# Blur, groups and graded max pooling on eight cores: six blur banks handed to ScalarE, one output bank to VectorE, and TensorE kept busy ahead of two stages

## The chip, the cores and the metric

The kernel runs on all 8 cores of one Trainium2 chip. Every core runs the same program on its own share of the data and no core waits for another. A time is device microseconds of one launch, taken on the slowest core. The profile is of one execution; its times are microseconds from the start of a core's span.

## The reference, cut to what matters

Two residual steps on an image `x` of 2 x 256 x 128 x 128 fp32 numbers. `_gn` normalizes over 32 groups of 8 channels.

```python
x = x + blur(_gn(x))        # 4x4 taps [1,3,3,1]x[1,3,3,1]/64 on each channel, wrapped at the borders
v = _gn(x)
gap = mean(v, axis=(2, 3))
s = relu(relu(gap @ w1.T + b1) @ w2.T + b2)     # one score per channel
q = clip(floor(s), 0, 5)
pools = [max pool of v, k x k, for k in (1, 3, 5, 7, 9, 11, 13)]
x = x + (s - q) * pools[q + 1] + (q + 1 - s) * pools[q] + v
```

So a channel needs only two neighbouring pools, but which ones is known when the score is, and the score needs the second step's group statistics of all channels of the image.

## The kernel before, in words

A core owns 64 channels of one image. They lie on 128 partitions, left half of the columns on 64 and the mirrored right half on 64 others, so that `own` is 128 partitions x 65 columns x 128 rows. A **bank** is 4 columns (512 numbers of a partition, one PSUM bank); there are 17 blur banks, the last of one column. Stages:

1. Statistics. `own` is loaded in pieces (`XT_CUTS`), VectorE takes `bn_stats` of each 4 columns as they arrive, TensorE sums over a group (`own_mean`), ScalarE takes the root (`own_std`), VectorE its reciprocal `own_r`.
2. Blur and first pool. TensorE's `blur(n)` (L494) makes bank n as products of small pieces of a second copy of the input, `blur_in`, with a matrix of taps: 40 products of 64 columns of weights, each of which loads its weights first, written to one of four PSUM banks in turn (`CONV_RING`). That copy arrives in five loads (`XC_CUTS`, semaphores `xc_in`), and bank n needs tile n + 1 as well. VectorE's `add_blur(n)` (L720) computes `own = own + own_r * bank`. When the banks of a chunk of columns are there, it pools the chunk (six instructions, L747 to L767). The chunks (`CUTS`) end at columns 4, 16, 32, 48, 60 and 64, and a chunk needs one column more, so chunk 1 needs banks up to 4, chunk 2 up to 8, chunk 3 up to 12, chunk 4 up to 15 and chunk 5 bank 16.
3. Statistics of the other channels. For each of 24 groups g, ScalarE's `pack(g)` (L615) shifts a loaded region, TensorE's `pair_products(g)` (L508, 32 products) takes its products with itself, and ScalarE's `take_pairs(g)` (L621) takes them out and makes room for the load of region g + 5 (`load_region`, issued on ScalarE's queue). `pair_products(g)` waits for `pack(g)` and `take_pairs(g - 2)`. `WOVEN` says after which blur banks one is put into TensorE's program. ScalarE also squares `own` in 16 pieces (`square_own`, L628), two each after g = 2 to 9. In the end TensorE weighs the pairs (L551) and VectorE works out the score.
4. Pools of radius 2 to 6. Each takes the pool before and widens it: along the columns (L751) and along the rows (L769), chunk by chunk on VectorE, into `pool_odd` and `pool_even` (in `arena`) in turn. The pools of radius 1 to 4 are stored to DRAM as tables, the score is worked out between chunks of radius 5, and GpSimd gathers each channel's rows from the tables. VectorE waits for that issue (`issued`).
5. Output. 16 banks. Banks 0 to 7 are finished by TensorE: four diagonal products (L567 from `own`, radius 5, radius 6; L578 from what was gathered, `slot`), and ScalarE takes them out (L670). Banks 8 to 15 get the gathered part by TensorE and the rest by VectorE: two multiply-adds for each 8 columns (L926), and one addition from PSUM for each bank (L942). SyncE stores the parts.

The order on each engine is that in which the program is written; an engine that waits holds up all that stands behind on it.

## Time and profile before

| what | value |
|---|---|
| runs of the kernel | 206.78, 210.76, 215.47 us (median 210.76) |
| the profiled execution | 206.55 us |
| its span on the slowest core (core 0) | 204.7 us |
| spans of all cores | 200.6 to 204.7 us |
| busy on core 0 | VectorE 170.9 us (83%), PE 138.6 (68%), ScalarE 60.1 (29%), GpSimd 30.3 (15%) |
| moved by DMA | 56.71 MB, 277 GB/s over the span |

The profiled execution took 206.55 us, 1.85 us more than its longest span. Busy times are sums over the program; what bounds a stage is read from the rows further down. In a row of the timeline, `x40` are 40 records merged, the second number runs from the first one's start to the last one's end, and the bracket is the idle time before and what ended it ("issue": nothing that the profile shows).

### The profile page before, as it was taken

What the parts mean: (1) busy time and instruction counts of PE and PEld (TensorE: products, weight loads), DVE (VectorE), ACT (ScalarE), POOL (GpSimd) and SP (SyncE); (2) the same over time, 40 slices, a digit from 0 to 9 for tenths busy, and PEclk for the clock granted to TensorE, in tenths of its full rate; (3) what the DMA queues carried; (4) which work ended last, traced back from release to release, by engine and by line L of the source; (5) the groups of instructions that cost most, each with busy time, mean ns of one, the idle gap of its engine ahead of it and who ended that gap; (6) DMA issues with size and microseconds to landing.
All of it is one profiled execution on the core that took longest, in us unless ns stands there. A gap on an engine that the chain in (4) does not pass through costs nothing.

```text
span 204.7 us, 3811 instructions; the slowest of 8 cores (200.6 to 204.7 us)
## 1 busy us (share of the span) xinstructions
PE 138.6 (68%) x1576; PEld 107.7 (53%) x1576; DVE 170.9 (83%) x212; ACT 60.1 (29%) x120; POOL 30.3 (15%) x90
## 2 busy tenths in 40 slices
PE   0000189793999999849998355997201099999992
PEld 0000189692999999749997444862200044433330
DVE  0067725893999979999999999999999859999993
ACT  2000000002523689996742222600000240002800
POOL 3578898000000000000000000000000430000000
PEclk9999999997699999996999878799855569999999
DMA  0999999999949889997899999999950099998477
GB/s 2 305 344 304 241 234 226 231 233 293 400 190 284 290 288 270 326 307 262 213 294 339 311 303 411 381 360 347 376 234 5 6 310 331 333 303 371 205 294 321
DMA packets 11856, 56.71 MB, mean 277 GB/s; under 512 B 2056, under 2 KB 2940, under 8 KB 9316
## 3 DMA queue, kind: packets, MB, share of 16 engines
q1 hardware_dynamic: 8528, 35.15, 52.3%
q10 hardware_dynamic: 2736, 12.94, 21.1%
q0 software_dynamic: 576, 8.39, 12.1%
q8 instruction: 12, 0.20, 0.4%
q14 instruction: 4, 0.03, 0.1%
HBM read 35.17 MB, written 20.97 MB: 274 GB/s over the span
## 4 chain that ended last, share of the span: by engine, by line
PE 33%; DVE 32%; issue 16%; DMA 13%; SPq 4%; DVEq 0%
DMA arena<-in_own_c 13%; PE conv_ps L494 11%; DVE along L751 10%; DVE arena L769 6%; PE conv_ps L567 6%; DVE pool_odd L769 6%; PE pair_ps L508 4%; PE conv_ps L578 4%; PE pair_ps L567 3%; SPq L341 2%; PE pair_ps L578 2%; PE small_ps L567 1%; PE shift_ps L567 1%; SPq L338 1%; PE small_ps L578 1%
## 5 line engine op out<-in xcount | busy, mean ns | idle before, releaser
L508 PE MATMUL pair_ps<-arena 128*64 128x154 f32 x768 | 58.9, 312 | 9.9 <-ACT arena L621 9.9
L508 PEld LDWEIGHTS pair_ps<-arena 128*64 128x64 f32 x768 | 54.8, 143 | 12.3 <-ACT arena L615 11.9
L615 ACT ACTIVATE arena<-arena,neg_shift 128x1024 f32<-128x1024 f32 x24 | 28.6, 1191 | 33.5 <-DMA arena<-in_groups_x 32.5
L494 PE MATMUL conv_ps<-blur_mat,arena 116*64 116x104 f32 (+4 forms) x660 | 33.9, 271 | 5.5 <-issue 4.7
L494 PEld LDWEIGHTS conv_ps<-blur_mat,arena 116*64 116x64 f32 x660 | 33.0, 162 | 6.2 <-issue 5.3
L751 DVE TENSOR_TENSOR along<-pool_odd 128x512 f32<-128x512 f32 (+2 forms) x18 | 28.1, 1572 | 0.1
L769 DVE TENSOR_TENSOR arena<-along 128x512 f32<-128x512 f32 (+2 forms) x18 | 28.0, 1571 | 0.0
L470 POOL DMA_INDIRECT arena<-pool_tables,addr x4 | 4.0, 990 | 126.6 <-DVE addr L863 125.7
L720 DVE SCALAR_TENSOR_TENSOR own<-conv_ps,own_r,own 128x512 f32<-128x512 f32 (+1 forms) x17 | 11.7, 722 | 10.9 <-PE conv_ps L494 10.9
L751 DVE TENSOR_TENSOR along<-arena 128x512 f32<-128x512 f32 (+2 forms) x12 | 18.7, 1570 | 2.4 <-POOL idle L472 2.4
L769 DVE TENSOR_TENSOR pool_odd<-along 128x512 f32<-128x512 f32 (+2 forms) x12 | 18.7, 1570 | 0.0
L516 PE MATMUL small_ps<-own_mv,cst 128*128 128x1 f32 x2 | 0.6, 348 | 23.8 <-DVE own_mv L703 23.8
L701 DVE BATCH_NORM_STATS2 bn<-own 128x6 f32<-128x512 f32 x16 | 9.9, 681 | 6.8 <-DMA own<-in_own_t 6.8
L516 PEld LDWEIGHTS small_ps<-own_mv,cst 128*128 128x128 f32 x2 | 0.5, 310 | 23.8 <-issue 23.8
L628 ACT ACTIVATE shift_ps<-own,own_neg 128x512 f32<-128x512 f32 x16 | 11.1, 691 | 1.2 <-issue 0.3
L621 ACT COPY arena<-pair_ps 128x154 f32<-128x154 f32 x24 | 6.5, 275 | 14.8 <-PE pair_ps L508 14.8
L567 PE MATMUL conv_ps<-own,diag 128*128 128x512 f32 x8 | 5.8, 891 | 6.0 <-DVE diag_pair L888 6.0
L670 ACT ACTIVATE own<-conv_ps,own_add 128x512 f32<-128x512 f32 x4 | 2.7, 687 | 22.2 <-PE conv_ps L567 22.2
L578 PE MATMUL conv_ps<-arena,diag_pair 128*64 128x512 f32 x32 | 7.3, 598 | 0.0
L638 ACT ACTIVATE own_std<-small_ps,eps 128x1 f32<-128x1 f32 x1 | 0.3, 261 | 23.6 <-PE small_ps L516 23.6
L567 PEld LDWEIGHTS conv_ps<-own,diag 128*128 128x128 f32 x8 | 2.2, 294 | 8.9 <-DVE diag_pair L888 6.1
L551 PE MATMUL pair_ps<-arena,setup_tmp 128*117 128x468 f32 x16 | 6.7, 568 | 0.0
(169 smaller groups left out, 156.8 us busy)
## 6 DMA issues: line engine op xcount, KB each, us to landing
arena<-in_groups_x ACTq DMA_DIRECT2D x19, 665.0 KB, 7.4
pool_tables<-pool_odd SPq DMA_DIRECT2D x4, 1024.0 KB, 11.5
pool_tables<-arena SPq DMA_DIRECT2D x4, 1024.0 KB, 17.9
arena<-in_own_c SPq DMA_DIRECT2D x3, 1120.0 KB
arena<-in_groups_x SPq DMA_DIRECT2D x5, 665.0 KB, 35.4
own<-in_own_t SPq DMA_DIRECT2D x3, 1024.0 KB, 12.0
pool_tables<-pool_odd SPq DMA_DIRECT2D x4, 768.0 KB, 13.6
pool_tables<-arena SPq DMA_DIRECT2D x4, 768.0 KB, 18.5
```

The costliest lines, as they stand in the source:

```text
L494: mm = nc.tensor.matmul(dst[mine, first:outs, a:b], blur_in[:, n + ahead, r, mine], mat, start=(ahead == 0), stop=(ahead == 1 or outs == 1))
L508: mm = nc.tensor.matmul(dst[mine], packed[g % PACKS][:, n * PATCH:(n + 1) * PATCH], region[g % TILES][:, r:r + NR, c:c + NC], start=(turn ...
L551: mm = nc.tensor.matmul(pair_ps[part][0:3 * LAG_COLS, 0:LAG_GROUPS * LAG_COLS], lag_blocks[:, turn], pairs[:, some, a:b], start=(turn == 0 ...
L567: return nc.tensor.matmul(out_ps[bank_no % len(out_ps)][:], diag[:, term, :], src, start=start, stop=stop)
L578: mm = nc.tensor.matmul(out_ps[i % len(out_ps)][mine], diag_pair[:], slot[n][half][:, a * H:b * H], start=start, stop=stop)
L615: nc.scalar.activation(dst, src, ACT.Identity, bias=neg_shift[:, g:g + 1], accum_out=chan_sums[:, g:g + 1]).then_inc(pack_done, 1)
L621: nc.scalar.copy(pairs[:, g, 0:NEAR], pair_ps[g % 2][:, 0:NEAR]).then_inc(pairs_out, 1)
L628: nc.scalar.activation(squares, own[:, 1 + n * SQ:1 + (n + 1) * SQ], ACT.Square, bias=own_neg[:], accum_out=own_sq[:, n:n + 1]).then_inc(s ...
L701: ins = nc.vector.bn_stats(bn[:, n], flat[:, n * BN:(n + 1) * BN])
L720: stt(mine, conv_ps[n % CONV_RING][:, 0:(b - a) * H].rearrange("p (w h) -> p w h", h=H), own_r[:], mine, ALU.mult, ALU.add).then_inc(blurr ...
L751: k = stepped(tt(dst, src[:, a:b], src[:, a + 2:b + 2], ALU.max))
L769: ins = tt(dst, src[:, :, 0:H], src[:, :, 2:H + 2], ALU.max)
```

## The change

- Banks 3, 6, 7, 10, 11 and 14 (`TAKEN`) are no longer added by VectorE. TensorE puts `own_std * x` into the bank first, a diagonal product of 512 columns (`diag` is made by ScalarE from the identity, `std_diag`), the blur is added to it, and ScalarE's `scale_bank(n)` writes `own_r` times the bank to `own`. The counter `blurred` counts the banks of VectorE, `scaled` those of ScalarE, and whoever waited for one waits for both.
- On ScalarE `scale_bank` stands among the first packs (`BEFORE_PACKS`): 3, 6, 7, then pack 0; 10, 11, then pack 1; 14, and then the loop with pack 2.
- `WOVEN` has no pair group after bank 11 any more.
- TensorE gets `keep_busy`: 5 products of the identity with 512 columns of `own` ahead of the statistics, when the third piece of `own` has arrived, and 4 ahead of the output stage. Nothing reads them.
- The first half of the weighing (`weigh(0)`) stands after pair group 16, into `shift_ps`; the second half where both stood.
- TensorE finishes 7 output banks and VectorE 9; VectorE's parts are 4, 8, 8, 8 and 8 columns. The stores follow.
- `own` is loaded in six pieces instead of five.

```diff
-XT_CUTS = [0, 16, 32, 48, 60, 65]
+XT_CUTS = [0, 16, 32, 44, 54, 60, 65]
...
-WOVEN = {11: 1, 12: 1, 13: 1, 14: 1, 15: 1, 16: 1}
+WOVEN = {12: 1, 13: 1, 14: 1, 15: 1, 16: 1}
+
+TAKEN = (3, 6, 7, 10, 11, 14)
+BEFORE_PACKS = [(3, 6, 7), (10, 11), (14,)]
...
+WEIGH_AFTER = 16
+WARM_FROM, WARM_FIRST, WARM_LAST = 2, 5, 4
...
-FULL_BANKS, BANKS_OUT = PIECE_BANKS, 2 * PIECE_BANKS
...
+FULL_BANKS, BANKS_OUT = 7, 2 * PIECE_BANKS
+
+DVE_PARTS = list(zip([FULL_BANKS * BANK_COLS, 32, 40, 48, 56], [32, 40, 48, 56, 64]))
...
             def blur(n):
 
                 if n >= CONV_RING:
-                    pe.wait_ge(blurred, n - CONV_RING + 1)
+                    if n - CONV_RING in TAKEN:
+                        pe.wait_ge(scaled, taken(n - CONV_RING + 1))
+                    else:
+                        pe.wait_ge(blurred, added(n - CONV_RING + 1))
...
+                if n in TAKEN:
+
+                    pe.wait_ge(std_diag, 1)
+                    nc.tensor.matmul(conv_ps[n % CONV_RING][:], diag[:, D_OWN, :], own[:, 1 + n * BANK_COLS:1 + (n + 1) * BANK_COLS].rearrange("p w h -> p (w h)"), start=True, stop=False)
...
+            def keep_busy(times, dst, src):
+
+                for _ in range(times):
+                    nc.tensor.matmul(dst[:], identity, src[:, 1:1 + BANK_COLS].rearrange("p w h -> p (w h)"), start=True, stop=True)
+
             pe.wait_ge(consts_in, 16)
             pe.wait_ge(fills, FILLS)
+            pe.wait_ge(xt_in[0], 16)
+            pe.wait_ge(xt_in[WARM_FROM], 16)
+            keep_busy(WARM_FIRST, pair_ps[0], own)
             own_mean(0)
             own_mean(1)
...
+                if g == WEIGH_AFTER:
+
+                    pe.wait_ge(weights_ready, 1)
+                    pe.wait_ge(pairs_out, LAG_GROUPS)
+                    weigh(0)
...
+            keep_busy(WARM_LAST, out_ps[0], own)
             pe.wait_ge(diag_ready, 4)
...
+            def scale_bank(n):
+
+                act.wait_ge(conv_done, n + 1)
+                nc.scalar.activation(own[:, 1 + n * BANK_COLS:1 + (n + 1) * BANK_COLS], conv_ps[n % CONV_RING][:].rearrange("p (w h) -> p w h", h=H),
+                                     ACT.Identity, scale=own_r[:]).then_inc(scaled, 1)
+
...
-            for g in range(PACKS - 1):
-                pack(g)
+            act.wait_ge(rate_ready, 1)
+            for g, ns in enumerate(BEFORE_PACKS):
+                for n in ns:
+                    scale_bank(n)
+                if g < PACKS - 1:
+                    pack(g)
...
                 while bank_no * BANK_COLS < cut(c)[1] + 1:
-                    add_blur(bank_no)
+                    if bank_no not in TAKEN:
+                        add_blur(bank_no)
                     bank_no += 1
```

The first place is the start of ScalarE's program of groups. Before, from the shift of the samples on:

```order
L640 ACTIVATE neg_shift<-shift_ps 128x24 [waits shift_mm]
L615 ACTIVATE arena,chan_sums<-arena,neg_shift 128x32x4x8 [waits region_in0,shifted]
L615 ACTIVATE arena,chan_sums<-arena,neg_shift 128x32x4x8 [waits region_in1]
L615 ACTIVATE arena,chan_sums<-arena,neg_shift 128x32x4x8 [waits region_in2]
L621 COPY arena<-pair_ps0 128x154 [waits pairs_done]
L606 DMA arena<-in_groups_x 128x1330
```

And now (`own<-conv_ps` is `scale_bank`, L657 is `pack`, L669 `take_pairs`):

```order
L663 ACTIVATE own<-conv_ps3,own_r 128x512 [waits conv_done,rate_ready,shifted]
L663 ACTIVATE own<-conv_ps2,own_r 128x512 [waits conv_done]
L663 ACTIVATE own<-conv_ps3,own_r 128x512 [waits conv_done]
L657 ACTIVATE arena,chan_sums<-arena,neg_shift 128x32x4x8 [waits region_in0]
L663 ACTIVATE own<-conv_ps2,own_r 128x512 [waits conv_done]
L663 ACTIVATE own<-conv_ps3,own_r 128x512 [waits conv_done]
L657 ACTIVATE arena,chan_sums<-arena,neg_shift 128x32x4x8 [waits region_in1]
L663 ACTIVATE own<-conv_ps2,own_r 128x512 [waits conv_done]
L657 ACTIVATE arena,chan_sums<-arena,neg_shift 128x32x4x8 [waits region_in2]
L669 COPY arena<-pair_ps0 128x154 [waits pairs_done]
```

The third pack, of group 2, waited for its region alone; now the taking out of bank 14 stands ahead of it, and the first copy of pairs and the first load of a region stand behind it.

The second place is TensorE's program around the same banks, from bank 13 (`conv_ps1`) over bank 14 (`conv_ps2`) to bank 15 (`conv_ps3`). Before:

```order
L494 MATMUL conv_ps1<-blur_mat,arena 64x4x26 [waits xc_in4,blurred]
...
L508 MATMUL pair_ps0<-arena 64x154 [waits pairs_out,pack_done]
...
L494 MATMUL conv_ps2<-blur_mat,arena 64x4x26 [waits blurred]
...
L508 MATMUL pair_ps1<-arena 64x154 [waits pairs_out,pack_done]
...
L494 MATMUL conv_ps3<-blur_mat,arena 64x4x26 [waits blurred]
```

And now:

```order
L516 MATMUL conv_ps1<-blur_mat,arena 64x4x26 [waits xc_in4,blurred]
...
L530 MATMUL pair_ps1<-arena 64x154 [waits pack_done]
...
L506 MATMUL conv_ps2<-own,diag 128x512 [waits std_diag,scaled]
...
L530 MATMUL pair_ps0<-arena 64x154 [waits pairs_out,pack_done]
...
L516 MATMUL conv_ps3<-blur_mat,arena 64x4x26 [waits scaled]
```

The group between banks 14 and 15 was group 3 and is group 2: the pack that it needs is the one that stands behind `scale_bank(14)` on ScalarE, and bank 15 stands behind it here.

The third place is the end of VectorE's program. Before, the multiply-adds and the first additions:

```order
L926 SCALAR_TENSOR_TENSOR own<-pool_odd,col,own 128x1024 [waits pool_chunk,base_ready]
L926 SCALAR_TENSOR_TENSOR own<-pool_odd,col,own 128x1024 x3
L926 SCALAR_TENSOR_TENSOR own<-arena,col,own 128x1024 [waits step] x4
L942 TENSOR_TENSOR own<-conv_ps0,own 128x512 [waits bank_done,step]
L942 TENSOR_TENSOR own<-conv_ps1,own 128x512 [waits bank_done]
```

And now:

```order
L985 SCALAR_TENSOR_TENSOR own<-pool_odd,col,own 128x512 [waits pool_chunk,base_ready]
L985 SCALAR_TENSOR_TENSOR own<-pool_odd,col,own 128x1024 x4
L985 SCALAR_TENSOR_TENSOR own<-arena,col,own 128x512 [waits step]
L985 SCALAR_TENSOR_TENSOR own<-arena,col,own 128x1024 [waits step] x4
L1001 TENSOR_TENSOR own<-small_ps,own 128x512 [waits bank_done,step]
L1001 TENSOR_TENSOR own<-conv_ps0,own 128x512 [waits bank_done,step]
```

One piece of 512 is added to each of the two rows of multiply-adds, and one bank (`small_ps`, bank 7) to the additions.

## Rows read from the trace of the kernel before

**Rows 1.** Cores: span and mean granted clock

```profile
core 0: 204.7 us, clock 0.908
core 1: 200.8 us, clock 0.915
```

**Rows 2.** Timeline: VectorE's last step of the first pool, core 0, core 1

```profile
82.48 0.17 DVE L787 MEMSET arena<- 128x128 f32 x1
...
78.70 0.17 DVE L787 MEMSET arena<- 128x128 f32 x1
```

**Rows 3.** Windows, core 0: length, busy time of each engine, PEclk, DMA, GB/s

```profile
82.50:163.50 81.00, 49.19 (x533) 42.16 (x529) 80.02 (x104) 29.70 (x65) 2.09 (x2) 0.84 0.83 281
```

**Rows 4.** Timeline, core 0: VectorE's additions of blur banks

```profile
45.95 2.06 DVE L720 SCALAR_TENSOR_TENSOR own<-conv_ps,own_r,own 128x512 f32<-128x512 f32 x3
...
51.44 0.75 DVE L720 SCALAR_TENSOR_TENSOR own<-conv_ps,own_r,own 128x512 f32<-128x512 f32 x1 [3.44 <-PE conv_ps L494]
...
59.67 2.75 DVE L720 SCALAR_TENSOR_TENSOR own<-conv_ps,own_r,own 128x512 f32<-128x512 f32 x4
...
69.90 1.41 DVE L720 SCALAR_TENSOR_TENSOR own<-conv_ps,own_r,own 128x512 f32<-128x512 f32 x2
...
72.76 0.75 DVE L720 SCALAR_TENSOR_TENSOR own<-conv_ps,own_r,own 128x512 f32<-128x512 f32 x1 [1.46 <-PE conv_ps L494]
```

**Rows 5.** Timeline, core 0: TensorE's products

```profile
29.77 7.24 PE L494 MATMUL conv_ps<-blur_mat,arena 116*64 116x104 f32 x120 [0.66 <-DMA arena<-in_own_c]
...
37.48 2.27 PE L494 MATMUL conv_ps<-blur_mat,arena 116*64 116x104 f32 x52 [0.15 <-DMA arena<-in_own_c]
40.95 5.20 PE L494 MATMUL conv_ps<-blur_mat,arena 116*64 116x78 f32 x128 [1.19 <-issue]
49.70 8.24 PE L494 MATMUL conv_ps<-blur_mat,arena 116*64 116x78 f32 x140 [3.55 <-issue]
...
59.90 1.74 PE L494 MATMUL conv_ps<-blur_mat,arena 116*64 116x104 f32 x40
...
70.97 1.75 PE L494 MATMUL conv_ps<-blur_mat,arena 116*64 116x104 f32 x40
...
92.22 0.39 PE L537 MATMUL small_ps<-own_sq,cst 128*128 128x16 f32 x2 [2.38 <-ACT shift_ps L628]
```

**Rows 6.** DMA queues, core 0, 38 to 39 us: packets, MB, share

```profile
q8 instruction: 1, 0.02, 7.6%
```

**Rows 7.** DMA queues, core 0, 46.5 to 47 us

```profile
q8 instruction: 1, 0.02, 15.1%
```

**Rows 8.** Windows, core 0, around idle stretches of TensorE

```profile
48.00:50.00 2.00, 0.30 (x4) 0.31 (x6) 0.00 (x1) 0.00 (x0) 0.00 (x0) 0.59 0.95 254
...
92.00:94.00 2.00, 1.78 (x15) 1.69 (x17) 2.00 (x2) 2.00 (x6) 0.00 (x0) 0.69 0.93 259
94.00:96.00 2.00, 2.00 (x18) 1.92 (x16) 2.00 (x2) 0.78 (x2) 0.00 (x0) 0.50 1.00 375
```

**Rows 9.** Groups of instructions by shape: ScalarE's pack, copy, taking out

```profile
L615 ACT ACTIVATE arena<-arena,neg_shift 128x1024 f32<-128x1024 f32 x24 | 28.6, 1191 | 33.5 <-DMA arena<-in_groups_x 32.5 <-issue 0.8
...
L621 ACT COPY arena<-pair_ps 128x154 f32<-128x154 f32 x24 | 6.5, 275 | 14.8 <-PE pair_ps L508 14.8
...
L670 ACT ACTIVATE own<-conv_ps,own_add 128x512 f32<-128x512 f32 x4 | 2.7, 687 | 22.2 <-PE conv_ps L567 22.2
```

**Rows 10.** Chain that ended last: diagonal products of the output stage

```profile
163.55 5.81 PE conv_ps L567 x8
169.36 1.72 PE pair_ps L567 x4
```

**Rows 11.** Timeline, core 0: VectorE's first and last work of the output

```profile
186.81 4.87 DVE L926 SCALAR_TENSOR_TENSOR own<-pool_odd,col,own 128x1024 f32<-128x1024 f32 x4
...
200.81 0.69 DVE L942 TENSOR_TENSOR own<-small_ps,own 128x512 f32<-128x512 f32 x1
```

**Rows 12.** Timeline, core 0: TensorE's weighing of the pairs

```profile
135.45 6.66 PE L551 MATMUL pair_ps<-arena,setup_tmp 128*117 128x468 f32 x16
```

More of the change, by code:

```diff
@@ L113, with added, taken @@
 SQ = HALF // SQUARES
-WOVEN = {11: 1, 12: 1, 13: 1, 14: 1, 15: 1, 16: 1}
+WOVEN = {12: 1, 13: 1, 14: 1, 15: 1, 16: 1}
+TAKEN = (3, 6, 7, 10, 11, 14)
+BEFORE_PACKS = [(3, 6, 7), (10, 11), (14,)]
+def added(n):
+    return sum(i not in TAKEN for i in range(n))
+def taken(n):
+    return sum(i in TAKEN for i in range(n))
 SQUARES_SUMMED = 10
+WEIGH_AFTER = 16
+WARM_FROM, WARM_FIRST, WARM_LAST = 2, 5, 4
 OWN_STD_AT = 14
 SQUARED = {g: 2 for g in range(2, 10)}
-FIRST_LOADS = ["xt1", "xt2", "xt3", "xt4"]
+FIRST_LOADS = ["xt1", "xt2", "xt3", "xt4", "xt5"]
 BLUR_LOADS = ["xc0", "xc1"]
@@ L136 @@
 FULL, SHARED = range(PIECES)
-FULL_BANKS, BANKS_OUT = PIECE_BANKS, 2 * PIECE_BANKS
-PART = 8
-DVE_PARTS = list(range(FULL_BANKS * BANK_COLS, HALF, PART))
-STORE_BANKS = 4
-STORE_ORDER = [("banks", 0), ("banks", 1), ("part", 0), ("part", 1), ("part", 2), ("part", 3)]
+FULL_BANKS, BANKS_OUT = 7, 2 * PIECE_BANKS
+DVE_PARTS = list(zip([FULL_BANKS * BANK_COLS, 32, 40, 48, 56], [32, 40, 48, 56, 64]))
+STORED_BANKS = [(0, 4), (4, FULL_BANKS)]
+STORE_ORDER = [("banks", 0), ("banks", 1), *(("part", n) for n in range(len(DVE_PARTS)))]
 C_EYE = 0
@@ L494, in blur @@
                             mm = nc.tensor.matmul(dst[mine, first:outs, a:b], blur_in[:, n + ahead, r, mine], mat,
-                                                  start=(ahead == 0), stop=(ahead == 1 or outs == 1))
+                                                  start=(ahead == 0 and n not in TAKEN), stop=(ahead == 1 and (n not in TAKEN or r == ROW_TILES - 1) or outs == 1))
                 mm.then_inc(conv_done, 1)
@@ L595, in _ @@
                 add_weighted(i, D_LAST, columns(pool_buf[1], a, b), stop=True).then_inc(bank_done, 1)
-            for half in range(2):
-                pe.wait_ge(gathered[SHARED][half], 16)
             for i in range(FULL_BANKS, BANKS_OUT):
-                pe.wait_ge(bank_out, i - FULL_BANKS + 1)
-                add_gathered(SHARED, i, start=True, stop=True).then_inc(bank_done, 1)
+                if i == PIECE_BANKS:
+                    for half in range(2):
+                        pe.wait_ge(gathered[SHARED][half], 16)
+                before = i - len(out_ps)
+                if before >= FULL_BANKS:
+                    pe.wait_ge(out_ready, sum(before * BANK_COLS >= b for a, b in DVE_PARTS) + 1)
+                elif before >= 0:
+                    pe.wait_ge(bank_out, before + 1)
+                add_gathered(i // PIECE_BANKS, i, start=True, stop=True).then_inc(bank_done, 1)
         @block.scalar
@@ L623, in square_own @@
             def square_own(n):
[L625 removed]
+                act.wait_ge(blurred, added((n + 1) * SQ // BANK_COLS))
+                act.wait_ge(scaled, taken((n + 1) * SQ // BANK_COLS))
                 if n:
```

52 lines of the change are left out of this document (29 added, 23 removed).

## The prediction

> **What bounds the kernel now.** I read the cores first, then VectorE's timeline, then TensorE's in the stretches where VectorE waits, and last the DMA queues.
>
> Core 0 is the slowest with 204.7 us, core 1 has 200.8 [rows 1]. The difference is there early: VectorE ends its first pool at 82.48 on core 0 and at 78.70 on core 1 [rows 2], and from there both take 122.2 and 122.1 us to the end. The reader should see in [rows 3] why: in the 81 us from 82.5 to 163.5 VectorE is busy for 80.0. After that it waits once for the issue of the gathers and goes on to its last instruction at 200.81 [rows 11]. So a microsecond won or lost before 82.5 is one at the end, and so is one in VectorE's output stage. What lies on other engines after 82.5 counts only if VectorE comes to wait for it.
>
> Before 82.5 VectorE does wait, for blur banks: 3.44 us for bank 8, until 51.44, and 1.46 us for bank 15, until 72.76 [rows 4]. TensorE is late there for three reasons.
> - Its input: it begins bank 1 at 29.77 and bank 4 at 37.48 when the loads have arrived [rows 5].
> - Its own instructions. It stands for 1.19 us before 40.95 and for 3.55 us before 49.70, and the profile names nothing that it waited for [rows 5]. Neither falls between two banks: 128 products lie between the two stops, and a product is a weight load and a multiplication, so 256 instructions. At 38 to 39 and at 46.5 to 47, some 3 us before each stop ends, one packet of the instruction queue is moved [rows 6, 7]. So I read the stops as a block of 256 instructions that had not arrived: with the DMA engines full, blocks come 8.75 us apart (49.70 less 40.95), and TensorE uses one up in 5.2.
> - Its clock. After the second stop the granted clock is 0.59 in the window of [rows 8], the 1.2 GHz level, and 140 products take 8.24 us [rows 5] where at 2.4 GHz 128 take 5.20 us. A bank of 40 costs about 1.55 us at the high level.
>
> One rule of the Trainium skill speaks against my reading: "Runtime: NRT & Kernel Launch", section "Instruction fetch mechanics", has a block of 256 instructions as well, but calls the cost of crossing from one to the next mostly hidden. The size agrees with this trace; the hiding does not where the input loads run, at 3.55 us. By that rule the stops would have another cause, and the third rival below, which has its own time and chance, would be likelier.
>
> **The start.** The sixth piece of `own` adds an issue of some 0.7 us on SyncE ahead of the blur's loads, covered by the loads already queued; the last statistics come perhaps 0.7 us earlier. Five products of `keep_busy` cost 0.86 us each at the high clock and 1.7 at the low one: in [rows 10] four cost 1.72 for two of them at the high level, and the eight records of 5.81 us begin at the low one. That is 4.3 to 8.6 us, with the third piece of `own` at about 16.5, so they end between 21 and 25, about when the statistics are due. What they can win is a warm clock for banks 0 to 3. On core 0 bank 1 waits for its load until 29.77 whatever the clock, and a second load lets bank 4 go at 37.48, so VectorE's chunk 1 gains nothing. I count 0.
>
> **Bank 8.** Removing banks 6 and 7 saves VectorE two of three additions in the 2.06 us of [rows 4], 1.4 us, but behind them it waits 3.44 us for bank 8: nothing is won there by itself. What moves bank 8 is the block of instructions. The 10 records of `keep_busy` and 6 of the added products of banks 3, 6 and 7 lie ahead of it, so the block ends 16 products earlier in the blur. Its arrival follows from the crossing two blocks before. That one comes 10 products earlier, 0.8 us at the low clock; where a core doesn't wait for its load and the clock is warm, 2 us earlier. I take 1.4: the block is there at 48.3 instead of 49.70. Bank 8 then has 36 products left instead of 20, 0.6 us at the high clock and 1.3 at the low one, which returns most of it. The next blocks come in less loaded stretches and did not stop TensorE.
>
> **Banks 9 to 12.** From 49.70 TensorE made 140 products in 8.24 us, a pair group (2.1 us) and bank 12, which begins at 59.90 and ends at 61.64 [rows 5]. Now: 36 products of bank 8, then 160 of banks 9 to 12, 196 x 0.039 = 7.6; two added products, 1.7; and the low clock as before, 8.24 - 140 x 0.039 = 2.8. That is 12.1 from 48.3, so bank 12 ends at 60.4, 1.2 us earlier. VectorE has finished chunk 2 at 59.7 and would take bank 12 at once: chunk 3 begins up to 1.2 us earlier.
>
> **Banks 13 to 15 are where I expect the loss.** Before: from 61.64 to the end of bank 15 at 72.7 TensorE makes three pair groups and three banks, 3 x 3.69 = 11.1 us without an idle moment. Now the same six pieces, plus
> - the added product of bank 14: 0.86;
> - a wait of TensorE for ScalarE. Group 2 stands between banks 14 and 15, and on ScalarE pack 2 stands behind `scale_bank(14)`. When bank 14 is done ScalarE takes it out (0.69, nearest row: the same shape of the output stage), packs (1.19 and 0.19 for reading the sums) and copies group 0 (0.28) [rows 9]; with the steps between them 2.55. What `scale_bank` costs is bounded by 0.69 there and by VectorE's 0.75 for the same bank; it hardly matters which. The wait is hidden nowhere: the pack used to be done long before. Queued behind it are bank 15 on TensorE, and VectorE's chunk 4 behind that;
> - the clock. After an idle stretch of 2.38 us before 92.22 [rows 5] the granted clock fell to the low level, 0.69 and then 0.50 [rows 8], and in 94 to 96 it made 18 pair products, 111 ns each against 67 at the high level. A stretch of 3.4 us at the low level costs 1.3. An idle 2.55 us is slightly more than that one; both ends are 0 and 1.3, and I take 1.3.
>
> So 11.1 + 0.9 + 2.5 + 1.3 = 15.8 after 60.4: bank 15 ends at 76.2, VectorE waits for it, and chunk 4 begins 3.5 us later than before. VectorE's three saved additions (banks 10, 11, 14: 2.1 us) are inside that wait. Bank 16 needs one group and 0.8 us and is hidden by chunk 4 (5.9 us).
>
> **82.5 to 186.8.** ScalarE's groups come some 5 to 7 us later (packs and region loads start behind group 0, at 72 instead of 60). The squares used to be ready at 92.2 and VectorE asks for their sum at 100.6: covered. The weighing ended at 142.1, VectorE asks at 144.4; moving one half ahead takes 3.3 of its 6.66 us [rows 12] off the end, so 138.8, plus the delay of the last region, against VectorE's 147.9. Up to 9 us of delay is covered. I count 0.
>
> **Output.** VectorE gets a bank more. Its eight took from 186.81 to 201.50 [rows 11], 14.7 us, 1.84 a bank: four pieces of 1024 in 4.87 make 0.65 for half a piece, twice, and about 0.62 for the addition: 1.9 us. TensorE was never idle from 163.55 to 200.8 and kept pace with VectorE; it loses three products of 0.86, and the four of `keep_busy` take over the low clock at its start (the 5.81 us of [rows 10] are 3.4 at the high level). It will be some 5 us ahead, and no time comes of that, since VectorE is busy throughout. A later gather or store isn't in the way: only bank 15 waits for VectorE's first part, 4 us ahead of need.
>
> **Sum.** +3.5 and +1.9 = +5.4 on a profiled 206.55: 211.9 us, 2.6% more. The median of the runs shown lies 4.2 above the profiled execution and one run 0.2 above; I take half of the 4.2 and say 214.
>
> **Rivals.**
> - *The wait is softer (0.25).* The clock doesn't fall, and the block of instructions arrives 2 us earlier on the slowest core: 3.5 - 1.3 - 0.6 = 1.6, less what ScalarE does faster. With 1.9 that is +1.5 to +3.5: 208 to 210 by the profiled execution, within 2%.
> - *More is added than I see (0.1).* Region loads that come later meet the tables of radius 2 and 3, and VectorE waits for a table or for the weighed pairs: +2 to +3 on top, 214 to 215.
> - *VectorE's work decides after all (0.1), the other side.* If bank 15 is done when VectorE has added bank 13 (about 69.4), each of the six additions counts: six at 0.69 is 4.1, and the waits of 3.44 and 1.46 go as far as TensorE is ahead. With the extra bank: between 1.9 - 4.1 = -2.2 and -7.1, so 204.3 to 199.4. It decides if the third block of instructions comes some 6 us earlier than I say, which would need a cause of the stops other than the queue. The packets of [rows 6, 7] speak against it.
> - *The warm clock isn't there.* TensorE idles between `keep_busy` and bank 0 and before bank 1 on core 0. Then bank 8 is later by up to 0.6: inside the range.
>
> **Chances and range.** My forecast's case has 0.55, of which about a quarter ends below +2% (4.1 us). Two per cent is about what a measurement of this kernel can tell from no change. Slower: 0.41 + 0.1 = 0.51; within: 0.14 + 0.25 and 0.02 of the other side's mild end = 0.41; faster: 0.08. The low end is the soft case by the profiled execution, 207; the high end is the harder case by the median, 206.55 + 8.9 + 4.2, about 220.
>
> **What would show it.** On TensorE an idle 2.5 us between banks 14 and 15, ended by ScalarE, then slow products; VectorE's wait for bank 15 grown from 1.46 to some 6 us; its first pool ending near 86 on the slowest core; 118.3 us and 1.9 more from there to its last instruction; stops without a name still 128 products apart, early in banks 5 and 8. I am wrong if bank 15 is waited for less than 3 us, or if the stops are gone.

## The result, and the profile after

The changed kernel takes 212.7 us (median of four runs), the kernel before 208.8 on the same chip. The ratio is 1.022, with a 95% interval from 1.015 to 1.030: slower, but whether by more than 2% is not decided. Executions fall into a fast and a slow state, the ratios compare fast ones alone (so that 1.022 is not the quotient of the two medians), and the profiled execution of the changed kernel counts, by a narrow margin, as slow (its cores 0 to 3 took 207.1 us at the median, cores 4 to 7 204.8). It took 211.04 us against 206.55. A later measurement of the changed kernel on another chip gave another picture (ratio 0.999, 0.993 to 1.005); it comes with the experiments, since it took those to understand it.

The cores, to be read against [rows 1]:

```profile
core 0: 208.6 us, clock 0.905
core 1: 205.6 us, clock 0.919
core 2: 209.5 us, clock 0.923
core 3: 202.8 us, clock 0.917
```

VectorE's additions of blur banks on core 0 answer to [rows 4], and the last step of its first pool to [rows 2]:

```profile
49.04 0.75 DVE L776 SCALAR_TENSOR_TENSOR own<-conv_ps,own_r,own 128x512 f32<-128x512 f32 x1 [3.60 <-PE conv_ps L516]
57.28 1.40 DVE L776 SCALAR_TENSOR_TENSOR own<-conv_ps,own_r,own 128x512 f32<-128x512 f32 x2
66.16 0.74 DVE L776 SCALAR_TENSOR_TENSOR own<-conv_ps,own_r,own 128x512 f32<-128x512 f32 x1
74.08 0.75 DVE L776 SCALAR_TENSOR_TENSOR own<-conv_ps,own_r,own 128x512 f32<-128x512 f32 x1 [7.18 <-PE conv_ps L516]
...
83.80 0.17 DVE L846 MEMSET arena<- 128x128 f32 x1
```

On core 0 bank 8 is there 2.4 us earlier (49.04 against 51.44), and chunk 3's first addition starts as much earlier (57.28 against 59.67). Over the cores the median gain at bank 8 is 0.6 us only, since they reach it at times that differ by up to 5 us in either kernel. The gain is gone at bank 15: on core 0 VectorE waits 7.18 us there instead of 1.46, and takes the bank 1.3 us later than before. On six of the eight cores this wait is 5.5 us, on two 7.1 to 7.2; before it was 0.8 to 1.5. The first pool ends at a median over the cores of 81.6 instead of 79.1. What doesn't depend on a core's start is the time from the first pooling instruction of chunk 2 to that of chunk 4: 20.6 to 21.6 us before, 23.3 to 23.4 on six cores now and 25.0 on two.

TensorE on core 0, against [rows 5]:

```profile
43.66 1.94 PE L516 MATMUL conv_ps<-blur_mat,arena 116*64 116x104 f32 x42
47.29 3.26 PE L516 MATMUL conv_ps<-blur_mat,arena 116*64 116x104 f32 x78 [1.69 <-issue]
...
54.29 3.33 PE L516 MATMUL conv_ps<-blur_mat,arena 116*64 116x104 f32 x79
...
64.51 1.77 PE L516 MATMUL conv_ps<-blur_mat,arena 116*64 116x104 f32 x40
68.50 3.19 PE L530 MATMUL pair_ps<-arena 128*64 128x154 f32 x32 [2.21 <-ACT arena L669]
71.41 2.63 PE L516 MATMUL conv_ps<-blur_mat,arena 116*64 116x104 f32 x40
```

Of the two stops without a name one is left, two products into bank 8, with 1.69 us instead of 3.55 (0.9 to 1.7 over the cores, against 1.4 to 4.1 before for the second stop). After it 78 products take 3.26 us, the high level; before, 140 took 8.24. Bank 12 ends at 57.6. Then comes the new wait: between bank 14 and bank 15 TensorE stands 2.21 us for the last of ScalarE's work. The clock on core 0 falls there:

```profile
68.00:70.00 2.00, 1.50 (x22) 1.53 (x24) 0.00 (x0) 2.00 (x7) 0.00 (x0) 0.95 0.87 312
70.00:72.00 2.00, 2.00 (x22) 2.00 (x20) 0.00 (x0) 1.17 (x3) 0.00 (x0) 0.50 0.97 290
```

These are windows of core 0; the third number from the end is the granted clock. At 0.50, the 1.2 GHz level, the group and the bank behind the wait take 3.19 and 2.63 us. On core 2, with the same 2.21 us of wait, they take 2.36 and 1.75:

```profile
69.72 2.36 PE L530 MATMUL pair_ps<-arena 128*64 128x154 f32 x32 [2.21 <-ACT arena L669]
71.89 1.75 PE L516 MATMUL conv_ps<-blur_mat,arena 116*64 116x104 f32 x40
```

The 1.7 us between these is why two cores wait 7.1 and six 5.5. ScalarE in that stretch on core 0, as in [rows 9]: it takes out bank 14, packs group 2 and copies group 0, one after another.

```profile
66.32 0.69 ACT L663 ACTIVATE own<-conv_ps,own_r 128x512 f32<-128x512 f32 x1 [8.29 <-PE conv_ps L516]
...
66.91 1.18 ACT L657 ACTIVATE arena<-arena,neg_shift 128x1024 f32<-128x1024 f32 x1
67.98 0.19 ACT L657 ACTIVATION_READ_ACCUMULATOR arena<-arena,neg_shift 128x1 f32 x1
68.08 0.28 ACT L669 COPY arena<-pair_ps 128x154 f32<-128x154 f32 x1
```

In the second half, the slowest core (2) waits once for the weighed pairs, which the kernel before did only on core 4:

```profile
147.09 0.65 DVE L866 TENSOR_TENSOR arena<-shift_ps,cst 117x468 f32<-117x468 f32 x1 [1.68 <-PE pair_ps L556]
```

Its output stage, against [rows 11], without a wait:

```profile
189.51 5.53 DVE L985 SCALAR_TENSOR_TENSOR own<-pool_odd,col,own 128x512 f32<-128x512 f32 x5
194.97 5.53 DVE L985 SCALAR_TENSOR_TENSOR own<-arena,col,own 128x512 f32<-128x512 f32 x5
...
205.20 0.68 DVE L1001 TENSOR_TENSOR own<-small_ps,own 128x512 f32<-128x512 f32 x1
```

From the first of these to the end of the last, below called **the last part**, it takes 16.37 us, on every core; before, core 0 had 14.69, and the cores 14.4 to 15.4. Core 2 against core 0 before, the slowest against the slowest: 0.9 us are lost up to the end of the first pool (83.39 against 82.48), 1.8 from there to the last part, below called **the middle** (106.1 us against 104.3), and 1.7 in the last part. On the median core the middle takes 104.3 us in both kernels.

### The profile page after: what moved, and what is told of

Its sections match the earlier page's. It is cut to its first block, busy times and chain, and to the rows that moved or that the text cites. A ratio compares the mean times of both kernels' runs of the same rounds, so it can differ in the third digit from the quotient of the medians.

```text
span 209.5 us, 3874 instructions; the slowest of 8 cores (202.8 to 209.5 us)
## 1 busy us (share of the span) xinstructions
PE 148.7 (71%) x1600; PEld 107.3 (51%) x1600; DVE 168.8 (81%) x209; ACT 63.1 (30%) x126; POOL 30.6 (15%) x90
## 3 DMA queue, kind: packets, MB, share of 16 engines
q10 hardware_dynamic: 2736, 12.94, 20.3%
q0 software_dynamic: 576, 8.39, 11.4%
## 4 chain that ended last, share of the span: by engine, by line
DVE 32%; issue 21%; PE 19%; DMA 19%; SPq 5%; POOL 1%; POOLq 1%; ACT 0%; DVEq 0%; ACTq 0%
PE conv_ps L516 13%; DMA arena<-in_own_c 10%; DVE arena L825 10%; DMA pool_tables<-arena 8%; DVE along L807 8%; DVE own L985 4%; DVE pool_odd L825 3%; PE pair_ps L530 3%; PE conv_ps L506 3%; SPq L355 2%; DVE own L1001 2%; POOL arena L485 1%; SPq L381 1%; DVE pool_odd L821 1%; DVE along L804 1%
## 5 line engine op out<-in xcount | busy, mean ns | idle before, releaser
L530 PEld LDWEIGHTS pair_ps<-arena 128*64 128x64 f32 x768 | 53.7, 141 | 18.2 <-ACT arena L657 17.2
L657 ACT ACTIVATE arena<-arena,neg_shift 128x1024 f32<-128x1024 f32 x24 | 28.6, 1191 | 24.2 <-DMA arena<-in_groups_x 23.9
L516 PEld LDWEIGHTS conv_ps<-blur_mat,arena 116*64 116x64 f32 x660 | 29.1, 145 | 8.5 <-issue 6.6
L516 PE MATMUL conv_ps<-blur_mat,arena 116*64 116x78 f32 (+4 forms) x660 | 30.7, 252 | 3.5 <-DMA arena<-in_own_c 2.3
L776 DVE SCALAR_TENSOR_TENSOR own<-conv_ps,own_r,own 128x512 f32<-128x512 f32 (+1 forms) x11 | 7.8, 714 | 16.2 <-PE conv_ps L516 16.2
L543 PE MATMUL pair_ps<-own,cst 128*128 128x512 f32 x10 | 6.3, 794 | 16.4 <-DMA own<-in_own_t 16.4
L543 PEld LDWEIGHTS pair_ps<-own,cst 128*128 128x128 f32 x10 | 2.5, 261 | 19.4 <-issue 19.4
L663 ACT ACTIVATE own<-conv_ps,own_r 128x512 f32<-128x512 f32 x6 | 4.1, 690 | 23.0 <-PE conv_ps L516 23.0
L669 ACT COPY arena<-pair_ps 128x154 f32<-128x154 f32 x24 | 6.4, 273 | 5.3 <-PE pair_ps L530 5.3
L687 ACT ACTIVATE own_std<-small_ps,eps 128x1 f32<-128x1 f32 x1 | 0.3, 262 | 23.3 <-PE small_ps L538 23.3
L506 PE MATMUL conv_ps<-own,diag 128*128 128x512 f32 x12 | 6.8, 644 | 0.0
L720 ACT ACTIVATE own<-own,own_add,col 128x4608 f32<-128x4608 f32 x1 | 4.2, 4227 | 8.4 <-DVEq L942 8.4
## 6 DMA issues: line engine op xcount, KB each, us to landing
pool_tables<-pool_odd SPq DMA_DIRECT2D x4, 1024.0 KB, 14.4
```

The lines of the kernel that those rows point to most:

```text
L506: nc.tensor.matmul(conv_ps[n % CONV_RING][:], diag[:, D_OWN, :], own[:, 1 + n * BANK_COLS:1 + (n + 1) * BANK_COLS].rearrange("p w h -> p ( ...
L516: mm = nc.tensor.matmul(dst[mine, first:outs, a:b], blur_in[:, n + ahead, r, mine], mat, start=(ahead == 0 and n not in TAKEN), stop=(ahea ...
L530: mm = nc.tensor.matmul(dst[mine], packed[g % PACKS][:, n * PATCH:(n + 1) * PATCH], region[g % TILES][:, r:r + NR, c:c + NC], start=(turn ...
L543: nc.tensor.matmul(dst[:], identity, src[:, 1:1 + BANK_COLS].rearrange("p w h -> p (w h)"), start=True, stop=True)
L657: nc.scalar.activation(dst, src, ACT.Identity, bias=neg_shift[:, g:g + 1], accum_out=chan_sums[:, g:g + 1]).then_inc(pack_done, 1)
L776: stt(mine, conv_ps[n % CONV_RING][:, 0:(b - a) * H].rearrange("p (w h) -> p w h", h=H), own_r[:], mine, ALU.mult, ALU.add).then_inc(blurr ...
```

## The experiments

In all of them the two numbers to watch are the same: VectorE's wait for bank 15, and the last part. Ratios are to the kernel before, run beside each on the same chip. Experiments 1 to 4 ran on one chip, 5 to 8 on a second, 9 to 11 on a third and 12 on a fourth.

**1. Group 2 first.** ScalarE packs group 2 and copies group 0 ahead of taking out bank 14:

```diff
             for g, ns in enumerate(BEFORE_PACKS):
+                if g == PACKS - 1:
+                    pack(g)
+                    take_pairs(0)
+                    load_region(TILES)
                 for n in ns:
                     scale_bank(n)
...
             for g in range(OTHERS):
+                if g == 0:
+                    continue
                 if g + PACKS - 1 < OTHERS:
                     pack(g + PACKS - 1)
                 take_pairs(g)
```

> The changed kernel, but ScalarE packs group 2, copies group 0 and issues the load of region 5 before it takes out bank 14, not after. If the loss is the wait of TensorE for ScalarE between banks 14 and 15: the idle 2.2 us of TensorE there goes, with it the fall of the clock behind it on the cores that show one, VectorE's wait for bank 15 goes from 5.5 us (7.2 on two cores) to 2.9 on all cores, and the ratio to the kernel before from 1.022 to about 1.009. If TensorE's blocks of instructions are what makes bank 15 late, the wait stays at 5.5 and the ratio at 1.022. If only the clock matters, two cores gain 1.7 us and the others nothing.

On core 0 bank 14 is followed by group 2 without a wait, and VectorE's wait is less than half:

```profile
66.10 1.77 PE L516 MATMUL conv_ps<-blur_mat,arena 116*64 116x104 f32 x40
67.70 2.31 PE L530 MATMUL pair_ps<-arena 128*64 128x154 f32 x32
69.84 1.73 PE L516 MATMUL conv_ps<-blur_mat,arena 116*64 116x104 f32 x40
```

```profile
71.60 0.75 DVE L782 SCALAR_TENSOR_TENSOR own<-conv_ps,own_r,own 128x512 f32<-128x512 f32 x1 [3.04 <-PE conv_ps L516]
```

The wait for bank 15 is 3.0 to 3.3 us on all eight cores, from chunk 2 to chunk 4 it takes 20.9 to 21.8 us, and the first pool ends at a median of 79.0, as before the change. The runs took 208.97 us (206.84 to 212.99, four runs) against 205.79 for the kernel before; they scatter too much for a ratio. So the order of three pieces of ScalarE's work is what costs the 2.5 us ahead of the first pool's end. The last part, at 16.4 us, is as long as in the changed kernel.

**2. No group between banks 14 and 15.**

```diff
-WOVEN = {12: 1, 13: 1, 14: 1, 15: 1, 16: 1}
+WOVEN = {12: 1, 13: 1, 15: 1, 16: 1}
```

> The changed kernel, but no pair group stands between banks 14 and 15 (group 2 follows bank 15, one group fewer is woven in). If the order on TensorE is what costs, bank 15 comes 2.2 us of waiting and 2.1 us of group 2 earlier, before VectorE has added bank 13 or up to 1.5 us after: its wait falls from 5.5 to about 1, its first pool ends 4.5 us earlier, the ratio is 1.000 to 1.003, since the extra output bank (1.7 us) remains against 3 additions saved behind bank 8 (2.1 us). If the blocks of instructions decide, the wait stays above 4. If the later groups and region loads come back as a new wait on VectorE, the first pool ends earlier and the end doesn't follow.

The wait is down to 0.9 to 1.1 us, from chunk 2 to chunk 4 it takes 18.8 us, and the first pool ends at a median of 76.8, 2.3 us earlier than before the change. Yet the time is 218.51 us, ratio 1.062 (1.054 to 1.070). VectorE waits now elsewhere, here on core 4 (us in total, times, longest):

```profile
DVE arena L866 <- PE pair_ps L556: 10.0, 1, 10.0
```

On the other cores it is 8.8 to 11.3. The weighing hangs on the last region packed, and ScalarE's row for the region of group 16 on core 0 says where the time went:

```profile
112.56 1.19 ACT L657 ACTIVATE arena<-arena,neg_shift 128x1024 f32<-128x1024 f32 x1 [10.07 <-DMA arena<-in_groups_x]
```

SyncE's stores of the radius-2 tables start as soon as VectorE has that pool, at 94.70 on this core against 104.02 in the changed kernel (first issue, line, and the number of stores; this run, then the changed kernel):

```profile
94.70 5.67 SPq L394 DMA_DIRECT2D pool_tables<-arena  x6
```

```profile
104.02 3.88 SPq L394 DMA_DIRECT2D pool_tables<-arena  x6
```

They run beside the region's load: the DMA engines are at a share of 1.02 from 100 to 104, where in the changed kernel it is 0.50. The middle takes 116.8 us at the median instead of 104.3. VectorE had won 2.3 us and lost 12.5; the last region is packed at a median of 142.3, against 133.0 in the changed kernel.

**3. Eight banks for TensorE again** (`FULL_BANKS = 8` and the parts of before).

> The changed kernel, but TensorE finishes 8 output banks and VectorE 8, as before. If VectorE bounds the output stage, its stage from the first multiply-add to the last addition goes from 16.4 us to 14.7 and the ratio from 1.022 to 1.014. If TensorE comes to bound it with 8 banks although it starts warm, the stage stays above 15.5 and the ratio above 1.018. If the store of the last part decides, nothing changes.

The last part is 14.44 us on all cores, 1.93 less, and nothing else is better: the wait for bank 15 is 5.5 on three cores and 7.1 on five. It took 210.35 us (208.97 to 212.3, four runs), again too scattered for a ratio.

**4. No `keep_busy`** (`WARM_FIRST, WARM_LAST = 0, 0`).

> The changed kernel without the nine products of keep_busy. If the warm clock is worth something in the blur: banks 0 to 2 run at 80 ns a product and not at 40, bank 8 comes 1 to 2 us later on cores that don't wait for the second load, and the ratio is 1.025 to 1.032. The stop of TensorE that falls after 2 products of bank 8 falls 10 products later there, after some 12, if it is a block of 256 instructions; if it is tied to a bank or to a load it stays where it is. The output stage stays as long, since VectorE bounds it. By the rival that the warm clock is lost before it is used: ratio 1.022.

212.37 us, ratio 1.027 (1.020 to 1.035), beside 1.022 on another chip: no difference that can be told. The place of the stop is what this run was for. On core 0:

```profile
44.59 2.27 PE L516 MATMUL conv_ps<-blur_mat,arena 116*64 116x104 f32 x52
48.58 2.83 PE L516 MATMUL conv_ps<-blur_mat,arena 116*64 116x78 f32 x68 [1.73 <-issue]
```

It comes after 52 products instead of 42, and on all eight cores 68 products follow it where 78 did. Ten records of `keep_busy` left out, and the stop moves ten products on: it is tied to the count of instructions. What `keep_busy` is worth ahead of the blur this run leaves open. The first pool ends at a median of 83.5, against 82.2 in experiment 3 on the same chip. On three cores (1, 3 and 6) the stop was 2.0 to 2.8 us long, the clock fell behind it (0.50 on core 1 from 50 to 52), and VectorE waited 0.8 to 1.25 us for bank 12; in the changed kernel no core did. Which of this is `keep_busy` and which is the scatter of the loads, one profile can't tell.

**5. The loads of the regions held back** until bank 8 is done, with the last columns of the blur's input (`xc4`) loaded ahead of them:

```diff
-THEN_LOADS = ["xc2", "xc3", "region0", "xc4", "region1", "region2", "region3", "region4"]
+THEN_LOADS = ["xc2", "xc3", "xc4", "region0", "region1", "region2", "region3", "region4"]
...
+                if name == "region0":
+                    sp.wait_ge(conv_done, 9)
                 load(name)
```

> SyncE starts the loads of the first five regions only when TensorE has done bank 8, and the last columns of the blur's input come ahead of them. Theory that TensorE's unnamed stop two products into bank 8 is a block of instructions that comes late since the DMA engines are full: it shrinks from 0.9 to 1.7 us to under 0.4 on all cores. Rival, the stop is a fixed price at every block's edge: it stays at 0.9 to 1.7. The packs of groups 0 to 2 come late by this change, so that the end of the first pool and the time say nothing here: 4 to 12 us longer.

On seven of eight cores the stop in bank 8 is gone altogether; on core 3 some 0.4 us are left of it (120 products take 5.26 us there, 4.88 on the others). Core 0 runs through it, and core 2's window shows the DMA engines at 0.13 of their time (last but one) against 1.00 in the changed kernel:

```profile
44.06 4.88 PE L518 MATMUL conv_ps<-blur_mat,arena 116*64 116x104 f32 x120
```

```profile
42.00:48.00 6.00, 6.00 (x118) 4.86 (x119) 5.04 (x6) 1.38 (x2) 0.00 (x0) 1.00 0.13 43
```

```profile
42.00:48.00 6.00, 5.44 (x86) 3.66 (x85) 5.46 (x6) 1.37 (x3) 0.00 (x0) 1.00 1.00 236
```

(the experiment, then the changed kernel). The shares are 0.09 to 0.16 on the eight cores, against 0.98 to 1.00. The one run took 219.97 us, 8.9 more than the changed kernel's profiled one: the packs are late, as expected, and VectorE waits 1.7 to 11.4 us for the weighing.

**6. Experiment 2 with the tables held** until 16 groups are packed:

```diff
                         exchange(pool_buf[buf])
+                        if radius == 2:
+                            sp.wait_ge(pack_done, 16)
```

> As the kernel whose third group of pairs stands behind bank 15, and SyncE also waits, ahead of the stores of the radius-2 tables, until 16 groups are packed: these stores then start near 102 instead of 94.7, as late as in the changed kernel (104). Theory that these stores, begun early, kept the region loads back: ScalarE's wait for the region of group 16 falls from 10.1 us to under 2, VectorE's wait for the weighing from 8.8 to 11.3 to 0 to 4, and the ratio from 1.062 to 1.00 to 1.03. Rival, the packs are late since group 2's pair products came behind bank 15, or since VectorE simply asks earlier: the wait for the weighing stays over 7 and the ratio over 1.045.

On core 0 the stores begin at 104.30, and ScalarE gets the region of group 16 at 106.65 instead of 112.56:

```profile
106.65 1.20 ACT L659 ACTIVATE arena<-arena,neg_shift 128x1024 f32<-128x1024 f32 x1 [1.69 <-DMA arena<-in_groups_x]
```

```profile
134.51 0.69 DVE L809 TENSOR_TENSOR along<-pool_odd 128x512 f32<-128x512 f32 x1 [3.72 <-DMA pool_odd<-pool_odd]
```

The last region is packed at a median of 135.1 instead of 142.3, and VectorE waits at most 0.9 us for the weighing. So the early stores are what made the last region late in experiment 2. The price is the second line: a new wait of 1.7 to 6.1 us for the exchange of the radius-3 pool, which is queued behind the stores, and since VectorE arrives later by it, the small wait for the weighing is in part its doing. The middle takes 110.2 us, so 6.6 of the 12.5 come back and 5.9 don't. The ratio is 0.990 (0.983 to 0.997), better than I had allowed for, but this chip is not that of experiment 2, and the traces don't put the gain before the last part: the median core begins it at 187.4 us, against 187.6 for the changed kernel and 185.5 for the kernel before at the same clock (experiments 11 and 12). What is won, is won in the last part, as the next experiments show.

**7 and 8. Eight banks with each repair.** First with experiment 1, then with experiment 6:

> Both repairs together: group 2 is packed and group 0's products are copied before ScalarE takes out bank 14, and TensorE finishes eight output banks, as the kernel before. If the two losses are independent, the gains add: VectorE's wait for bank 15 near 3.1 us instead of 5.5 to 7.2, first pool's end at a median near 79.1, the last part (first multiply-add to the end of the last addition) 14.4 instead of 16.4. That is within 0.3 us of the kernel before at both ends: ratio 0.995 to 1.003. Rival, a bound behind VectorE (the weighing of the pairs, which hangs on the last regions' loads): VectorE waits 1 us or more for it on several cores, and the ratio stays at 1.01.

> The same, and TensorE finishes eight output banks. If the wait for the weighing has gone with the held stores, the end of the first pool is near 76.8 as there, the last part 14.4, and the time 2 us under the kernel before: ratio 0.985 to 0.995. If the weighing is still late, the 1.9 us of the last part still come off, since they lie behind it: ratio 0.009 under that of the kernel with seven banks.

Both missed. The ratios are 1.007 (0.995 to 1.019) and 1.005 (0.994 to 1.016). Eight banks made experiment 6 worse, by 1.5% from centre to centre (the two intervals just overlap), where they should have given 0.9% back. In the first of the two, the last part is 14.44 us on two cores and 20.4 on six. Core 5 and core 0, windows from 180 on (the third number from the end is the clock):

```profile
180.00:190.00 10.00, 10.00 (x32) 3.84 (x30) 9.89 (x10) 5.50 (x8) 0.00 (x0) 1.00 0.51 190
```

```profile
180.00:190.00 10.00, 10.00 (x32) 3.31 (x29) 9.90 (x10) 1.70 (x3) 0.00 (x0) 0.81 0.54 220
...
190.00:200.00 10.00, 10.00 (x30) 3.48 (x30) 6.12 (x7) 3.80 (x6) 0.00 (x0) 0.81 0.61 252
```

Core 0 was granted 0.81 for the whole output, steadily, neither of the two levels. TensorE is then the one that ends last, and VectorE waits for every one of its eight banks:

```profile
194.82 4.43 PE L614 MATMUL conv_ps<-arena,diag_pair 128*64 128x512 f32 x16
```

```profile
196.22 0.69 DVE L1007 TENSOR_TENSOR own<-conv_ps,own 128x512 f32<-128x512 f32 x1 [2.87 <-PE conv_ps L614]
...
203.50 0.69 DVE L1007 TENSOR_TENSOR own<-small_ps,own 128x512 f32<-128x512 f32 x1 [0.29 <-PE small_ps L614]
```

With seven banks and the same 0.81 (experiment 6) the last part is 17.2 to 17.5 us. In every other profile of experiments 5 to 12, too, the length of the last part goes with the core's clock. So the clock that TensorE is granted at the output decides which split is better. The profiles of the two kernels and of experiments 1 to 4 had 0.86 to 1.00 on every core from 165 to 195; on the three chips of the later ones most cores had 0.81, and the kernel before took 213 to 214 us there instead of 206 to 209. It isn't a matter of the chip alone: in experiments 7, 8 and 11 two neighbouring cores (4 and 5, or 6 and 7) had 1.00 while the six others had 0.81.

**9 and 10. The first repair with the tables held,** with seven and with eight banks.

> Group 2 packed and group 0 copied ahead of the take-out of bank 14, the radius-2 tables' stores held until 16 groups are packed, seven output banks on TensorE. Expected on all cores: wait for bank 15 near 3.1 us, no wait for the weighing over 1 us, and up to 2 us of wait for the exchange of the radius-3 pool behind the held stores. The ratio depends on the clock that TensorE is granted at the output: at 1.00 VectorE ends last and the last part is 16.4 us against 14.4 to 14.7 before, ratio 1.005 to 1.012; at 0.81 the kernel with eight banks waits there for TensorE (last part 20.4) and the one with seven takes 17.2, ratio 0.975 to 0.99. Rival: the clock at the output is of no matter, and the ratio is 1.005 to 1.012 either way.

> The same with eight banks. At a clock of 1.00 at the output the last part is 14.4 us and the ratio 0.995 to 1.000, 0.009 under that with seven banks; at 0.81 the last part is 20.4 us and the ratio 0.015 above that with seven banks.

All cores had 0.81 at the output in both profiles. Seven banks: 209.71 us against 214.2, ratio 0.984 (0.976 to 0.991), the last part 17.2 to 17.4. Eight: 213.31, ratio 0.996 (0.992 to 1.001), the last part 20.3 to 20.7. The waits were less clean than expected: with seven banks five cores waited 3.0 to 3.1 us for bank 15 and the others 3.3, 3.9 and 4.6, and three cores still waited 1.4 to 2.5 for the weighing. Seven banks with both repairs has the lowest ratio at 0.81, though its interval overlaps that of experiment 6. At 1.00 it was not run. Experiment 1 is near it and is no faster there than the kernel before (its profiled execution took 207.36 us, against a median of 205.79), so nothing here shows a version that is faster at both clocks.

**11. The changed kernel once more,** on the chip of experiments 9 and 10.

> The changed kernel once more, beside the others of this call. If the clock at the output is 1.00, its ratio is 1.02 as before. If it is 0.81, the 2.5 us lost at bank 15 stay, but the last part takes 17.2 us where the kernel before, with eight banks and a cold start of them, takes 20.4 or more: ratio 0.98 to 1.00.

215.01 us against 214.2, ratio 0.999 (0.993 to 1.005). Bank 15 is waited for 5.5 to 7.1 us as in the first profile, and the last part takes 17.2 to 17.5 on the six cores at 0.81 and 16.4 on the two at 1.00. Eight products of the output on core 0, at 0.81, and on core 4, at 1.00:

```profile
189.33 4.49 PE L603 MATMUL conv_ps<-arena,diag 128*128 128x512 f32 x8
```

```profile
186.01 3.70 PE L603 MATMUL conv_ps<-arena,diag 128*128 128x512 f32 x8
```

**12. The kernel before once more.**

> The kernel before itself, profiled once more, to see its last part where TensorE is granted 0.81 at the output. Theory: there TensorE ends last; its eight banks start at a clock of 0.50 near 163.5, VectorE waits for them 5 us and more, and the last part is over 19.5 us on every core at 0.81 (14.4 to 15.4 at 1.00). Rival, the eight banks are in time even then, and the kernel is slow there for another cause: the last part stays under 16. If all cores are granted 1.00 the run says nothing of this.

All cores had 0.81. The last part takes 21.8 to 22.5 us. On core 2:

```profile
164.58 6.72 PE L567 MATMUL conv_ps<-own,diag 128*128 128x512 f32 x8 [6.00 <-DVE diag_pair L888]
```

```profile
202.41 0.69 DVE L942 TENSOR_TENSOR own<-conv_ps,own 128x512 f32<-128x512 f32 x1 [4.92 <-PE conv_ps L578]
```

TensorE starts the output at the 1.2 GHz level (the window from 160 to 170 has 0.50), is busy without a gap from 164.6 to the end, and VectorE waits 4.9 us for its first bank. At this clock the changed kernel is 5 us better in the last part, by one bank less and a start at a higher clock behind `keep_busy` (its first eight products take 4.4 to 4.5 us on the cores at 0.81, not 6.72), and it loses 1.5 us up to the first pool's end (median 82.05 against 80.55). Eight banks behind `keep_busy` took 20.3 to 20.7 us (experiment 10), so of the 5 some 1.7 are the start's and some 3.2 the bank's. What stays open is that these make 3.5 us, near the 3.0 by which the two profiled executions differ (215.22 and 212.25, on two chips), while the ratio is 0.999. The first was above its kernel's median (214.51) and the second 2.8 us under its own; what the changed kernel's longer executions lost has no trace.

## Why the prediction was right, and where its steps missed

The forecast was 214 from a sum of 211.9 for the profiled execution; measured were 212.7 and 211.04. The sum's two large terms were right in kind, but that the total came so near is in part luck. Of the 3.5 us put down for bank 15 the slowest core lost 0.9, and a term put at 0, the middle, brought 1.8. That it all held for one clock only, the prediction did not say.

- **What bounds the kernel.** VectorE, with every microsecond before the first pool's end passed on: core 0 lost 1.3 there and 0.35 more until the last part. Right for that clock. At 0.81 it is TensorE that ends the kernel before, and "TensorE kept pace with VectorE" holds no longer. The prediction itself has TensorE never idle from 163.55 to 200.8; a resource busy without a gap beside the bound has no slack that can be counted on, and the rival on the other side should have been this one.
- **The start: 0.** Banks 1 and 4 do wait for their loads, as it said (TensorE waits 2.05 and 0.76 us on core 0), so on this core nothing was won. Experiment 4 doesn't settle it for the others: its ratio, 1.027 (1.020 to 1.035), allows for 0 and for 1% beside 1.022.
- **The stops are blocks of 256 instructions that come late.** Shown by experiments 4 and 5: they move with the count of instructions and all but vanish when the DMA engines are free. The rule of the Trainium skill ("Runtime: NRT & Kernel Launch", section "Instruction fetch mechanics"), that crossing to the next block is mostly hidden, holds in experiment 5 at a DMA share of 0.09 to 0.16; in the changed kernel, at 0.98 to 1.00, the crossing costs 0.9 to 1.7 us. The other stop was expected to stay, early in bank 5. It falls just ahead of that bank, and only cores 4, 6 and 7 show one, of 0.2 to 0.6 us.
- **Bank 8: block at 48.3.** It was there at 47.29, with 38 products of the bank left, not 36. Mis-sized by 1.0 us.
- **Banks 9 to 12: end at 60.4.** They ended at 57.6 on core 0. The step took "the low clock as before"; after a stop of 1.69 us instead of 3.55 the clock did not fall, and the 2.8 us put down for it were not spent. From the block's arrival the stretch took 10.3 us, not 12.1.
- **Banks 13 to 15: 15.8 us.** 16.4 on core 0 (57.6 to 74.0). The wait for ScalarE is 2.21 us, not 2.55. The fall of the clock behind it cost 1.7 us, but on two of eight cores only, where 1.3 was put on all; in the profiles of experiments 3, 4, 5 and 11 it fell on five, three, six and four. So bank 15 came at 74.0, not at 76.2, and chunk 4 began 1.3 us later on core 0, not 3.5; over the cores the first pool ended 2.5 later. Experiment 1 confirms the mechanism: with that order changed, 2.5 us come back.
- **82.5 to 186.8: 0, "up to 9 us of delay is covered".** The weakest step. Core 2 waited 1.7 us for the weighing. The step put the groups 5 to 7 us later and VectorE's asking 3.5 us later. On core 0 the last region was packed 7.2 us later (138.20 against 131.00) and VectorE asked 1.3 us later, so that the slack was used up, and VectorE waited 0.3 us; core 2's last region came at 139.23. And it took that delay as fixed, where it depends on what VectorE's own progress sets off: in experiment 2 an earlier VectorE had 6 table stores run beside a region's load, and the middle grew by 12.5 us. The rival "more is added" had this mechanism, with a price of 2 to 3 us, and a part of it came true on the slowest core.
- **Output: +1.9.** 1.7, by experiment 3 1.93. `keep_busy` ahead of it brought nothing with seven banks at 1.00, as said: the last part is 16.37 us with it and 16.36 to 16.37 without (experiment 4). With eight banks it may have brought up to 0.9 us: 14.44 on all cores with it (experiment 3), 14.4 to 15.4 in the kernel before.

The signs that it named: the wait for bank 15 is 5.5 to 7.2 (some 6), the idle stretch ended by ScalarE is there, the slow products behind it only on two cores; the first pool ended at 83.4 on the slowest core, not near 86, and from there to its last instruction it took 121.8 us, not 120.2. The stop in bank 8 stayed, the one ahead of bank 5 was gone on five cores.

## What to carry to other kernels

When work is moved onto an engine that another one waits for between two of its steps, write out that engine's whole queue at that point: three small pieces in the wrong order cost 2.5 us here, more than the median core had won at bank 8. Before counting slack on a second engine, ask at which clock it holds, and take the split that does not tip over at the lower one. And before making an engine earlier, look for what its progress starts; transfers that it sets off can take the DMA engines from those that the real bound needs. Last, compare ratios from two chips only with the clock of both beside them: experiment 6 looked like a win by its repair and was one by its last part.

## What the runs showed of the hardware

- **Instructions come over the same DMA engines as data.** With a DMA share near 1.00 TensorE stood up to 4.1 us at a block's edge (1.4 to 4.1 before, 0.9 to 1.7 in the changed kernel, in bank 8), with 0.09 to 0.16 not at all on seven cores and some 0.4 us on one.
- **A granted clock of 0.81 for a whole stage,** on all cores or on most, and on other chips 1.00 for the same kernel and stage. Two cores could be at 1.00 beside six at 0.81, and the two were neighbours. Eight products of 128x512 took 4.49 us at 0.81 and 3.70 at 1.00. It moved the kernel before from 206 to 209 us to 213 to 214, more than the change did.
- **The same idle stretch, two outcomes.** After 2.21 us of idle TensorE, with the same work ahead, the clock fell on two cores and stayed on six; over five profiles with this wait (the changed kernel twice, experiments 3, 4 and 5) it fell on 20 of 40 cores. The length alone doesn't decide. After a stop of 2.00 us in experiment 4 the clock fell on core 1, and 68 products took 4.04 us; after one of 2.91 us in the kernel before it stayed at 1.00 on core 2, and 127 took 5.16 us:

```profile
47.59 4.04 PE L516 MATMUL conv_ps<-blur_mat,arena 116*64 116x78 f32 x68 [2.00 <-issue]
```

```profile
50.00:52.00 2.00, 2.00 (x24) 1.86 (x21) 1.97 (x2) 0.00 (x0) 0.00 (x0) 0.50 1.09 390
```

```profile
45.92 5.16 PE L494 MATMUL conv_ps<-blur_mat,arena 116*64 116x78 f32 x127 [2.91 <-issue]
```
